# Differential attention: the exponential in two halves, and a second pass of layernorm statistics

### What is the reference?

```python
scores = jnp.einsum('bhqd,bhkd->bhqk', q, k)            # 16 half-heads of 64
scores = jnp.where(causal[None, None], scores, -jnp.inf)
attn = jax.nn.softmax(scores.astype(jnp.float32), axis=-1)
attn = attn.reshape(B, H, 2, T, T)                      # T = 2048, H = 8
attn = attn[:, :, 0] - lam * attn[:, :, 1]
out = jnp.einsum('bhqk,bhkd->bhqd', attn, v)            # v: 8 heads of 128
out = layernorm(out) * (1.0 - LAMBDA_INIT)              # over the 128 of a head
```

### What was edited?

In `emit_exp` one activation of 1024 columns becomes two of 512, one for each half-head, and `emit_exp` returns the semaphore values of both. In `emit_av` the wait for ScalarE moves into the loop over the half-heads, each of which waits for its own half. After the loop over `qh`, and before the wait ahead of the Ln, a loop over the 16 tiles is added that issues `bn_stats` and `bn_aggr` on every `zraw`; the same two operations inside the loop over `qh` are still there.

```diff
-                    P.act(lambda e, pw=pw, g=g: e.activation(
-                        out=self.big_b[:, (g % 4) * 1024:(g % 4) * 1024 + 1024],
-                        in_=pw[:, 0:1024], func=AF.Exp, scale=0.125, bias=self.neg8_col))
+                    a0 = P.act(lambda e, pw=pw, g=g: e.activation(
+                        out=self.big_b[:, (g % 4) * 1024:(g % 4) * 1024 + 512],
+                        in_=pw[:, 0:512], func=AF.Exp, scale=0.125, bias=self.neg8_col))
+                    a1 = P.act(lambda e, pw=pw, g=g: e.activation(
+                        out=self.big_b[:, (g % 4) * 1024 + 512:(g % 4) * 1024 + 1024],
+                        in_=pw[:, 512:1024], func=AF.Exp, scale=0.125, bias=self.neg8_col))
                     exp_ms[g % 2] = self.ACT.n
-                    return self.ACT.n
+                    return (a0, a1)
 
                 def emit_av(g, act_ms):
                     kts = (2 * g, 2 * g + 1)
-                    P.wait("pe", self.ACT, act_ms)
                     if oput[0] == 0:
                         P.wait("pe", self.DVE, fixup_ms[o])
                     for hi in range(2):
+                        P.wait("pe", self.ACT, act_ms[hi])
                         ob = obs[hi]
...
                     P.dve(lambda e, zraw=zraw: e.bn_stats(st[:, 136:142], zraw))
                     P.dve(lambda e, qt=qt: e.bn_aggr(st[:, 192 + 2 * qt:194 + 2 * qt], st[:, 136:142]))
                 fixup_ms[o] = self.DVE.n
+            st = self.stats
+            for qt in range(NT):
+                zraw = self.zstrip[:, 2048 + qt * 128: 2048 + (qt + 1) * 128]
+                P.dve(lambda e, zraw=zraw: e.bn_stats(st[:, 136:142], zraw))
+                P.dve(lambda e, qt=qt: e.bn_aggr(st[:, 192 + 2 * qt:194 + 2 * qt], st[:, 136:142]))
             dv = self.DVE.n
             P.wait("act", self.DVE, dv)
```

### What does the profiler show before the change?

How to read it: one execution, slowest core, us unless ns; L and a number is a source line. 1 busy time by engine, 2 the same in 40 slices (tenths; PEclk the granted TensorE clock), 3 DMA queues, 4 the chain that set the end, 5 groups by cost and what they waited for, 6 DMA issues and landing times.

```text
span 4564.8 us, 56709 instructions; the slowest of 8 cores (4515.5 to 4564.8 us)
## 1 busy us (share of the span) xinstructions
PE 2553.9 (56%) x18262; PEld 1249.7 (27%) x18326; DVE 1447.0 (32%) x3373; ACT 1468.3 (32%) x1602; POOL 331.6 (7%) x258
## 2 busy tenths in 40 slices
PE   2367445645656556187623675265566666543775
PEld 0134202223333321144201442022233333202441
DVE  3121044633343324021222211456333334331212
ACT  1007412304555531017210073133055555300371
POOL 0000004620000000000000000056100000000000
PEclk9685557776777778575556755587767676875755
DMA  4310432032021130600153103400320111324003
GB/s 118 68 23 1 61 83 53 33 83 54 20 38 20 24 61 36 111 1 1 40 168 74 19 1 60 110 31 35 91 40 20 38 20 24 61 68 80 1 1 97
DMA packets 421265, 224.62 MB, mean 49 GB/s; under 512 B 358230, under 2 KB 366678, under 8 KB 420978
## 3 DMA queue, kind: packets, MB, share of 16 engines
q1 hardware_dynamic: 214610, 109.55, 9.3%
q10 hardware_dynamic: 180224, 67.13, 6.6%
q0 software_dynamic: 26144, 44.31, 6.2%
HBM read 114.20 MB, written 79.76 MB: 42 GB/s over the span
## 4 chain that ended last, share of the span: by engine, by line
PE 37%; DVE 19%; ACT 15%; DMA 10%; issue 9%; ACTq 6%; SPq 2%; DVEq 1%; POOL 0%; POOLq 0%
ACT big_b L956 7%; ACT big_b L594 6%; ACTq L202 5%; PE pw L977 5%; PE pw L614 3%; PE pw L936 3%; PE pw L676 3%; PE pw L525 3%; PE pw L792 3%; PE pw L1063 3%; PE pw L582 2%; PE pw L479 2%; PE pw L352 2%; PE pw L350 2%; DVE zstrip L1032 2%
## 5 line engine op out<-in xcount | busy, mean ns | idle before, releaser
L956 ACT ACTIVATE big_b<-pw,c 128x1024 bf16<-128x1024 f32 x576 | 641.7, 1114 | 668.8 <-PE pw L945 421.4
L594 ACT ACTIVATE big_b<-pw 128x1024 bf16<-128x1024 f32 x512 | 524.6, 1025 | 730.7 <-PE pw L582 704.8
L977 PE MATMUL pw<-vstrips,big_b 128*128 128x129 bf16 x4352 | 429.8, 254 | 433.7 <-ACT big_b L956 189.9
L977 PEld LDWEIGHTS pw<-vstrips,big_b 128*128 128x128 bf16 x4352 | 326.7, 114 | 565.6 <-issue 565.4
L769 PE MATMUL pw<-big_b,reg_a 128*128 128x512 bf16 x1002 | 278.8, 442 | 309.5 <-DMA reg_a<-lnx_d 166.3
L614 PE MATMUL pw<-vstrips,big_b 128*128 128x65 bf16 x4096 | 306.9, 240 | 156.5 <-ACT big_b L594 95.6
L936 PE MATMUL pw<-qk_strm 64*128 64x256 bf16 x2304 | 318.1, 328 | 33.1 <-DMA vstrips<-vhat_d 32.8
L614 PEld LDWEIGHTS pw<-vstrips,big_b 128*128 128x128 bf16 x4096 | 237.9, 125 | 359.6 <-issue 359.6
L582 PE MATMUL pw<-qk_strm 64*128 64x256 bf16 x2048 | 297.9, 403 | 6.7 <-issue 5.2
L317 ACT ACTIVATE scr<-x_res 128x1024 f32<-128x1024 f32 x96 | 101.4, 1057 | 486.9 <-DVE stats L315 380.5
L350 PE MATMUL pw<-scr,c 128*1 128x512 f32 x128 | 89.0, 786 | 277.5 <-DVE qk_bf L348 213.3
(11 more groups left out here) (172 smaller groups left out, 2751.8 us busy)
## 6 DMA issues: line engine op xcount, KB each, us to landing
x_res<-x SPq DMA_DIRECT2D x2, 8192.0 KB
y<-x_res SPq DMA_DIRECT2D x2, 8192.0 KB
lnx_d<-qk_bf ACTq DMA_DIRECT2D x48, 256.0 KB, 2.0
lnx_d<-pt ACTq DMA_DIRECT2D x48, 256.0 KB, 2.1
vstrips<-vhat_d SPq DMA_DIRECT2D x16, 516.0 KB
big_b<-ffn_wkT POOLq DMA_DIRECT2D x4, 2048.0 KB, 17.5
big_b<-ffn_wvT POOLq DMA_DIRECT2D x4, 2048.0 KB, 23.8
zhat_d<-zstrip SPq DMA_DIRECT2D x16, 512.0 KB
```

What stands on the lines that cost most here:

```text
L594: P.act(lambda e, pw=pw, g=g: e.activation(out=self.big_b[:, (g % 4) * 1024:(g % 4) * 1024 + 1024], in_=pw[:, 0:1024], func=AF.Exp, scale= ...
L956: P.act(lambda e, pw=pw, g=g: e.activation(out=self.big_b[:, (g % 4) * 1024:(g % 4) * 1024 + 1024], in_=pw[:, 0:1024], func=AF.Exp, scale= ...
L977: vst=vst, first=first, last=last: e.matmul(ob[:, qi * 129:(qi + 1) * 129], self.big_b[:, (g % 4) * 1024 + hi * 512 + ki * 256 + qi * 128: ...
```

### What were the times without the change?

| | before |
|---|---|
| time, median of 2 runs | 4604.7 us (4562.93 to 4646.47) |
| the profiled execution | 4566.44 us, span 4564.8 us |
| spans of the 8 cores | 4515.5 to 4564.8 us |
| mean granted TensorE clock, core 0 | 0.673 |
| busy TensorE / VectorE / ScalarE | 2553.9 / 1447.0 / 1468.3 us |
| attention core, first batch (1051 to 1692 us) | ScalarE busy 325.8 us, TensorE 379.0 us, clock 0.72 |

### What was expected?

It took ScalarE's exponentials (or TensorE's scores where slow) to bound each pair, and VectorE's statistics before the Ln its end. 4605 + 176 (statistics) + 85 (split) = 4866 us, range 4790 to 4950 us.

### What happened to the run time?

The kernel now needs 5.7% more time.

| | before | after |
|---|---|---|
| time, median | 4563.9 us (10 runs) | 4817.8 us (11 runs) |
| ratio, 95% interval | | 1.0567 (1.0539 to 1.0594) |
| span of the profiled execution, slowest core | 4564.8 us | 4809.5 us |
| mean granted clock of that core | 0.673 | 0.647 |
| seven pairs of the first batch, Ln to Ln | 526.3 us, 75.2 each | 646.3 us, 92.3 each |

The kernel is 254 us slower. The ratio compares only runs in the faster of the chip's two states, so it lies a little above the quotient of the two medians (1.056). The ten runs of before put its median 41 us lower than the two that stood ahead of the prediction. All of the loss lies in the differential attention of the two batches: the two stretches from the first exponential to the last Ln took 1192 us together and now take 1459 us, 267 us more.

What follows compares the result with a forecast made beforehand.

Steps and rivals of the forecast that it cites:

- The sum of 4866 us: Whole kernel: starting time 4605 us plus 176 us for added statistics plus 85 us for the split exponential.
- The size of the added statistics: End of each pair, before the Ln: sixteen operation pairs of 0.69 us, 11.0 us per pair, 176 us over 16 pairs.
- 20 us either way for the clock: Whole kernel: a further 20 us could come or go with TensorE's clock.
- Why nothing overlaps them: End of each pair: ScalarE stands at the Ln, TensorE has at most two groups of scores, so all 176 us are exposed.
- The split exponential: Attention core: fixed cost paid twice, 0.40 us per group; idle time and early release hide more than half, leaving 85 us.
- 228 us: Split's cost if all were exposed: 0.40 us in each of 576 groups.
- The rival: AV waits of 195 us vanish, ScalarE's extra hides: 4586 us; called unlikely (0.03 within 2%, 0.01 faster by over 2%).

### Why was the prediction right, and which step of it was not?

The sum of 4866 us lies 48 us above the measured 4817.8 us and the time is inside the range. Most of that distance is the starting point: the two times given before the prediction had a median of 4604.7 us, ten runs have 4563.9 us. Of the change itself 261 us were predicted and 254 us measured. That these two lie 7 us apart is in part luck: the added operations alone cost 193 us where 176 were predicted, the split alone 80 us where 85 were, and together they cost less than the sum of both.

**The main cause.** The 16 added pairs of `bn_stats` and `bn_aggr` per pair of heads make most of the loss: alone they cost 193 us (ratio 1.0421). They recompute on VectorE what stands there already, at the one place where VectorE sets the pace of all engines.

**The size of the added statistics: right.** 0.69 us for each tile, 11.0 us per pair and 176 us in all were predicted. ScalarE's wait at the Ln grew by 174 us, from 79.8 to 253.9 us, and nothing was hidden. With the statistics alone it grew by 177 us; the other 16 us of that kernel's 193 come with a lower granted clock inside the pair (0.67 against 0.74). The prediction allowed 20 us either way for the clock; that the clock causes the 16 us is a reading, and no run tested it.

**Why nothing overlaps them: this step failed.** The prediction held that nothing overlaps the operations because ScalarE stands at the Ln with the next exponentials queued behind. With the same operations moved behind the point for which the Ln waits, writing to unused columns, ScalarE was released after 4.95 us as before, and the kernel still took 162 us more: its second stall per pair, which ends with the first fix-up of the next pair, grew from 7.9 to 17.9 us. What held instead is VectorE's line across the boundary: last fix-up of the old pair, the statistics, the normalisation (6.65 us), the store and the wait for it (about 4.9 us), first fix-up of the new pair, and only then the third block of queries. TensorE stands still in two places on that line, 5.4 and 7.9 us per pair in the kernel before. Work put in front of the Ln lengthens the first stall (to 15.7 us), work put behind it the second (to 17.9 us). The prediction named only the first, up to the next exponential, and not the wait for the fix-up behind it. Had the advice been drawn from it to move the statistics behind the Ln, it would have gained 31 us of 193; where these 31 us come from was not separated (the clock over seven pairs was 0.69 there and 0.67 with the statistics ahead of the Ln).

**The split exponential: right in size.** 85 us were predicted, as less than half of 228 us, because ScalarE's idle time and the early release of the first half's matmuls should hide the rest; alone the split cost 80 us (ratio 1.018, 1.0149 to 1.021). The 85 were an assumption and not a sum, so the closeness is partly luck; both things that hide show below. A half takes 689 ns where 705 were interpolated. The Trainium skill's page "VectorE: DVE Perf Modes", section "The TRN2 errata — SBUF-src ops pay a fixed extra latency per instruction", gives for ScalarE reading PSUM 172 cycles plus one per column at 1.2 GHz; that would be 427 ns between 512 and 1024 columns, and the trace shows 425 ns (1114 less 689), so the slope agrees; the fixed part here is larger, 262 ns (689 less 427) against its 143 ns. About 90 ns of it go with the bias column: the exponentials of 1024 columns elsewhere in this kernel that have none took 1024 ns and not 1114. What the exponentials do between two starts is seen in the kernel after:

```profile
1200.48 0.69 ACT L956 ACTIVATE big_b<-pw,c 128x512 bf16<-128x512 f32 x1
...
1201.06 0.61 PE L936 MATMUL pw<-qk_strm 64*128 64x256 bf16 x4
1201.26 0.69 ACT L959 ACTIVATE big_b<-pw,c 128x512 bf16<-128x512 f32 x1
...
1202.05 0.69 ACT L956 ACTIVATE big_b<-pw,c 128x512 bf16<-128x512 f32 x1
...
1202.42 0.40 PE L936 MATMUL pw<-qk_strm 64*128 64x256 bf16 x4
1202.83 0.69 ACT L959 ACTIVATE big_b<-pw,c 128x512 bf16<-128x512 f32 x1
...
1203.61 0.69 ACT L956 ACTIVATE big_b<-pw,c 128x512 bf16<-128x512 f32 x1
```

From one first half to the next it is 1.57 us and then 1.56 us, before and after the scores go from 0.61 us to 0.40 us for four matmuls. Inside a block of queries of the kernel before a group took 1.21 us where TensorE was fast and 1.53 us where it was slow (the exponential of 1.12 us and a wait of 0.41 us). So the split costs about 0.36 us per group in the fast stretches and nearly nothing in the slow ones, and between such groups the fast clock no longer buys anything. Where one block of queries ends and the next begins, ScalarE still waits for scores, and there the clock counts: with the split alone it waits 1.12 us before the last group of a block and 1.39 us before the first of the next at a clock of 0.50, and 0.26 and 1.02 us at full clock. This reading explains in part why 80 us and not the possible 207 us (0.36 us in 576 groups) were paid; no run tested it by itself.

**The rival: a part of it was there.** As the strongest way to no loss the prediction named an early release that removes all 195 us in which AV matmuls wait for an exponential, with ScalarE's extra time hidden. With the exponential in halves and every AV group waiting for both, the kernel took 152 us more; with the early release 80 us more. The release gives back about 72 us and not 195 us, and 80 us of the split's cost stay.

**The sum of the parts.** 80 and 193 us are 273 us, and the full change costs 254 us (246 to 271 by its interval; the intervals of the two parts are 68 to 96 and 181 to 205 us, so by the times alone the shortfall is not sure). In pairs of the first batch, one trace of each kernel, it is 6.3 and 13.1 us alone and 17.1 us together. The missing 2.3 us are about the 2 us per pair by which the statistics alone exceed their own duration. A reading that no run tested: with the split in place a slower TensorE costs less, since inside a block ScalarE's 1.57 us set the pace.

### What carries over to other kernels?

Where a stage ends and the next begins, follow the chain past the first stall to the first steady group: an engine's queue of fix-up, normalisation, store and next fix-up can hold several stalls of another engine, and work added on it is paid nearly in full at either of the two places tried here (193 and 162 us for 175 us of operations). Remove such work, or take it off that line (no run here tried the second), and check when moving a loop that the original is gone. Halving an instruction to release its consumer early gives something only against a second fixed cost; compare both where that engine is the bound, and not by its share of busy time.

### What did the runs show of the hardware that was not expected?

The granted clock did not follow the length of the stalls alone. Over seven pairs it was 0.74 before, 0.63 with the split alone (stalls at the end of a pair nearly unchanged), 0.67 with the statistics ahead of the Ln and 0.69 with the same operations behind it, although that last kernel has the longest single stall (17.9 us). Why the split lowers it, with the same matmuls, stays open.

At one end of a pair of the kernel before the clock fell to 0.50, which is 1.2 GHz, at 1194.3 us, inside TensorE's first stall, and rose again at 1231.7 us. Between the end of the second stall (1212.3 us) and that rise TensorE was busy for 15.9 of 19.4 us; in the 37.5 us at full clock that followed it was busy for 24.4 us. The Trainium skill's page "TensorE: Matmul & The Clock Gate", section "Part 1: The HAM clock gate (the "warmup" mystery)", calls the lower level the default that activity releases; the trace agrees in that the clock fell in a stall and rose after work without a long stall, but TensorE was no busier at full clock than in the 19.4 us before the rise. How much of the split's 80 us comes through the clock and how much through ScalarE's fixed cost was not separated.
